# Graph and feature-attention layer with a routed feed-forward block: a change to how pair weights are copied, how the router's product is laid out, and the order of the first feed-forward steps

## The edit

1. The copies of the pair weights (APART) keep the order of their source: (source, head) with the two heads interleaved, instead of head after head. The copy now reads and writes pairs of neighbouring words. VectorE's readers, the product with the weights and the mask, read every second word instead of consecutive ones.
2. The router's product changes sides. Before, a tile of tokens was loaded as TensorE's weights (128x125) and the 16 router columns were streamed, 40 times. Now the router's weights are loaded (128x32: 16 columns that count and 16 others beside them) and 125 tokens are streamed, 20 times; tiles 0 to 3 go to four column groups of the array with the tiles innermost, tile 4 follows. The result stands as (expert, token), so ScalarE copies it to SBUF and TensorE turns it back with two transposes. A sixth DMA loads the router's extra columns.
3. The first half of the shared expert's first product for tile 0 is put ahead of those transposes, and VectorE takes it ahead of the logits.
4. In the shared expert's loop the product with CWT and EB2 is issued ahead of the wait for ScalarE's copy of the turned hidden rows, not behind it.
5. The turning of the first expert turn's tokens (`turn_tokens(0)`, `take_tokens(0)`) is moved from behind the shared expert into its last tile. On ScalarE, for tile 0, the copy of the turned rows comes before the sigmoid of tile 1.

```diff
--- before.py
+++ after.py
@@ -218,7 +218,7 @@
         QT, KT = QK[:, 0], QK[:, 1]
         PAIRW = [ARENA[0:P, s * 5000:(s + 1) * 5000].rearrange("p (s h) -> p s h", h=H) for s in range(2)]
 
-        APART = [x.rearrange("p (e n) -> p e n", e=2) for x in (EXPB[0:P, 0:2 * N], EXPB[0:P, 2 * N:4 * N], ATTRS[0:P, 0:2 * N])]
+        APART = [x.rearrange("p (n e) -> p n e", e=2) for x in (EXPB[0:P, 0:2 * N], EXPB[0:P, 2 * N:4 * N], ATTRS[0:P, 0:2 * N])]
         AGG = ZB[:, 0:KD * N].rearrange("p (k n) -> p k n", k=KD)
 
         TS = [YTFREE[0:P, s * N:(s + 1) * N] for s in range(4)]
@@ -283,7 +283,8 @@
         SB2 = ATTRS[0:P, 768:1280]
         GATEB = FREE[0:P, 2304:2320]
         SACT = FREE[0:P, 2320:2328]
-        GATEW = FREE[:, 2328:2392].rearrange("p (k e) -> p k e", k=KD)
+        GATEW = ATTRS[:, 0:(KD + 1) * NE]
+        LT = TRB[:, 1024:1024 + 2 * P]
 
 
         EWS = nc.alloc_sbuf_tensor_at("EWS", [128, S1 * EW1_WORDS + S2 * EW2_WORDS], F32, offset=offset["QK"] + 4 * 2392)
@@ -788,23 +789,43 @@
             transposes("yf", 0, Z, 2)
             ready(RV, ("yf", 0, 2, 2))
             ready(RA, ("yf", 0, 2, 3))
-            wait(gate_loaded, 16 * 5)
-            b = bank_for(RV, ("gate",))
-            for t in range(T):
+            wait(gate_loaded, 16 * 6)
+            b = bank_for(RA, ("gate",))
+            for tiles in (range(4), range(4, T)):
                 for k in range(KD):
-                    ins = pe.matmul(b[0:P, t * NE:(t + 1) * NE], YT[:, k, t * P:(t + 1) * P], GATEW[:, k, :], start=(k == 0), stop=(k == KD - 1))
-            ins.then_inc(vec_filled, 1)
+                    for t in tiles:
+                        g, n0 = t % 4, P * (t // 4)
+                        ins = pe.matmul(b[32 * g:32 * g + 2 * NE, n0:n0 + P], GATEW[:, k * NE:(k + 2) * NE], YT[:, k, t * P:(t + 1) * P],
+                                        start=(k == 0), stop=(k == KD - 1), tile_position=(0, 32 * g))
+            ins.then_inc(act_filled, 1)
+
+            def turn_tokens(b):
+                s = b % 2
+                pe.wait_ge(xg_loaded[s], 16 * (b // 2 + 1))
+                if b >= 2:
+                    pe.wait_ge(xgt_ready, b - 1)
+                for k in range(KD):
+                    ins = pe.transpose(XT_BANK[s][:, k * 128:(k + 1) * 128], XG[s][:, k * 128:(k + 1) * 128], ident[:, :])
+                ins.then_inc(xt_filled, 1)
+
+            def shared_half(t, half):
+                b = bank_for(RV, ("sh", t, half))
+                for k in range(KD):
+                    ins = pe.matmul(b[0:P, 0:NI], YT[:, k, t * P:(t + 1) * P], SW1[:, k, half * NI:(half + 1) * NI],
+                                    start=(k == 0), stop=(k == KD - 1))
+                ins.then_inc(vec_filled, 1)
 
             def shared_hidden(t):
                 for half in range(2):
-                    b = bank_for(RV, ("sh", t, half))
-                    for k in range(KD):
-                        ins = pe.matmul(b[0:P, 0:NI], YT[:, k, t * P:(t + 1) * P], SW1[:, k, half * NI:(half + 1) * NI],
-                                        start=(k == 0), stop=(k == KD - 1))
-                    ins.then_inc(vec_filled, 1)
+                    shared_half(t, half)
 
             wait(ffn_w_loaded, 16 * 3)
-            shared_hidden(0)
+            shared_half(0, 0)
+            b = bank_for(RV, ("logits",))
+            ready(RA, ("gate",))
+            pe.transpose(b[0:P, 0:128], LT[:, 0:P], ident[:, :])
+            pe.transpose(b[0:P, 128:128 + 2 * NE], LT[0:2 * NE, P:2 * P], ident[0:2 * NE, 0:2 * NE]).then_inc(vec_filled, 1)
+            shared_half(0, 1)
             shared_hidden(1)
             b = bank_for(RA, ("rank",))
             wait(picked_ready, 1)
@@ -830,24 +851,17 @@
                 for k in range(KI):
                     ins = pe.transpose(b[:, k * P:(k + 1) * P], TE[t % 2][0:P, k * 128:(k + 1) * 128], ident[0:P, 0:P])
                 ins.then_inc(act_filled, 1)
-                ready(RA, ("st", t))
                 ready(RA, ("cwt", 1))
                 b = bank_for(RV, ("so", t))
                 pe.matmul(b[0:P, :], CWT[:, t * P:(t + 1) * P], EB2, start=True, stop=False)
+                ready(RA, ("st", t))
+                if t == T - 1:
+                    turn_tokens(0)
                 for k in range(KI):
                     ins = pe.matmul(b[0:P, :], TET[t % 2][:, k * 128:k * 128 + P], SW2[:, k, :], start=False, stop=(k == KI - 1))
                 ins.then_inc(vec_filled, 1)
 
             ready(RV, ("so", T - 1))
-
-            def turn_tokens(b):
-                s = b % 2
-                pe.wait_ge(xg_loaded[s], 16 * (b // 2 + 1))
-                if b >= 2:
-                    pe.wait_ge(xgt_ready, b - 1)
-                for k in range(KD):
-                    ins = pe.transpose(XT_BANK[s][:, k * 128:(k + 1) * 128], XG[s][:, k * 128:(k + 1) * 128], ident[:, :])
-                ins.then_inc(xt_filled, 1)
 
             def turn_hidden(b):
                 pe.wait_ge(te_ready, b + 1)
@@ -891,7 +905,6 @@
                 ins.then_inc(o_filled, 1)
 
             pe.wait_ge(routed, 1)
-            turn_tokens(0)
             for b in range(TURNS + 1):
                 if b < TURNS:
                     hidden(b)
@@ -945,7 +958,9 @@
                     sp.dma_start(XAGAIN[SPLIT:P], x_rows[SPLIT:P]).then_inc(x_again, 16)
 
                     sp.wait_ge(agg_filled, GP)
-                    sp.dma_start(GATEW, A["L0_ffn_gate_w"].rearrange("(k p) n -> p k n", p=128)).then_inc(gate_loaded, 16)
+                    gate_w = A["L0_ffn_gate_w"].rearrange("(k p) n -> p k n", p=128)
+                    sp.dma_start(GATEW[:, NE:].rearrange("p (k e) -> p k e", k=KD), gate_w).then_inc(gate_loaded, 16)
+                    sp.dma_start(GATEW[:, 0:NE], gate_w[:, 0, :]).then_inc(gate_loaded, 16)
                     sp.dma_start(GATEB, A["L0_ffn_gate_b"].partition_broadcast(P)).then_inc(gate_loaded, 16)
                     sp.dma_start(SW2, A["L0_ffn_shared_w2"].rearrange("(k p) n -> p k n", p=128)).then_inc(gate_loaded, 16)
                     sp.dma_start(SB2, A["L0_ffn_shared_b2"].partition_broadcast(P)).then_inc(gate_loaded, 16)
@@ -1300,7 +1315,7 @@
                             act.wait_ge(pairw_loaded[dt % 2], 32 * (dt // 2 + 1))
                         if j >= 3:
                             wait(p_ready, 2 * (j - 3) + 2)
-                        nc.scalar.copy(APART[j % 3], PAIRW[dt % 2][:, :, 2 * hp:2 * hp + 2].rearrange("p s e -> p e s")).then_inc(weights_apart, 1)
+                        nc.scalar.copy(APART[j % 3], PAIRW[dt % 2][:, :, 2 * hp:2 * hp + 2]).then_inc(weights_apart, 1)
 
                     weights_of_pair(0)
                     for j in range(GP + 3):
@@ -1366,6 +1381,9 @@
                     high_part(WPER * (L + 1))
             begin_form("yf", 0)
             from_column_form("yf", 0, 2)
+            b = fill_of(("gate",))
+            nc.scalar.copy(LT[:, 0:P], b[:, 0:P])
+            nc.scalar.copy(LT[0:2 * NE, P:2 * P], b[0:2 * NE, P:2 * P]).then_inc(act_drained, 1)
             wait(logits_ready, 1)
             nc.scalar.activation(LOGIT, LOGIT, ACT.Exp).then_inc(gate_exp, 1)
             def load_tokens(b):
@@ -1422,9 +1440,12 @@
                                EW2[:, bass.ds(slot, 1), :, :].rearrange("p s k n -> p s (k n)")).then_inc(ew2b_ready, 1)
 
             for t in range(T):
+                if t == 0:
+                    shared_turned(t)
                 if t + 1 < T:
                     shared_sigmoid(t + 1)
-                shared_turned(t)
+                if t:
+                    shared_turned(t)
                 if t == 1:
                     act.wait_ge(routed, 1)
                     act.wait_ge(mx_ready, 1)
@@ -1436,8 +1457,8 @@
                     act.wait_ge(h_filled, b - 1)
                 nc.scalar.copy(XGT[b % 2], XT_BANK[b % 2][:, :]).then_inc(xgt_ready, 1)
 
+            take_tokens(0)
             act.wait_ge(vec_drained, RV.count(("so", T - 1)))
-            take_tokens(0)
             act.wait_ge(rows_placed, 16)
             load_rows(1)
             load_rows(2)
@@ -1758,7 +1779,7 @@
                         def weigh(i):
                             wait(sexp_done, i + 1)
                             wait(weights_apart, i // 2 + 1)
-                            V.tensor_tensor_reduce(out=TS[i % NTS], in0=TS[i % NTS], in1=APART[(i // 2) % 3][:, i % 2, :], scale=1.0, scalar=0.0,
+                            V.tensor_tensor_reduce(out=TS[i % NTS], in0=TS[i % NTS], in1=APART[(i // 2) % 3][:, :, i % 2], scale=1.0, scalar=0.0,
                                                    op0=ALU.mult, op1=ALU.add, accum_out=den[:, i % NTS:i % NTS + 1]).then_inc(p_ready, 1)
 
                         if j < GP:
@@ -1768,7 +1789,7 @@
                                 wait(weights_apart, j + 1)
                                 if dt == 0:
                                     wait(slots_zeroed, 16 * (TURNS + 1))
```

(26 more changed lines are left out.)

## What the kernel has to compute

```python
# graph attention (N=625, H=8, DH=64); the kernel does it densely over all 625 x 625 pairs
a  = einsum('ehd,ehd->eh', q[src], k[dst]) + dist_attn + path_attn
e  = exp(a - segment_max(a, dst)[dst])
sa = e / segment_sum(e, dst)[dst]
agg = segment_sum(v[src] * sa[:, :, None], dst)          # then Wo, norm, MLP of 2048

# feed-forward (I=384, E=16, K=2)
h = xf @ shared_w1 + shared_b1                            # 512 -> 768
z = swiglu5(h, shared_act) @ shared_w2 + shared_b2
w, idx = top_k(softmax(xf @ gate_w + gate_b), 2)          # gate_w: 512 x 16
w = w / sum(w)
y = sum over the two chosen experts of w * expert(xf)     # expert_w1, swiglu5, expert_w2
out = x + y + z
```

## Where the time went without the edit

| | before |
|---|---|
| median of 3 runs | 1152.09 us (1148.75 to 1152.48) |
| the profiled execution's own time | 1143.89 us |
| span in its profile | 1142.0 us |
| PE busy | 1016.0 us (89%) |
| DVE busy | 681.2 us (60%) |
| ACT busy | 562.8 us (49%) |
| POOL busy | 278.9 us (24%) |
| mean granted TensorE clock | 0.975 |

### One profiled run, no edit

How to read it: one execution, slowest core, us unless ns; L and a number is a source line. 1 busy time by engine, 2 the same in 40 slices (tenths; PEclk the granted TensorE clock), 3 DMA queues, 4 the chain that set the end, 5 groups by cost and what they waited for, 6 DMA issues and landing times.

```text
span 1142.0 us, 15877 instructions
## 1 busy us (share of the span) xinstructions
PE 1016.0 (89%) x5993; PEld 757.4 (66%) x5993; DVE 681.2 (60%) x1282; ACT 562.8 (49%) x915; POOL 278.9 (24%) x237
## 2 busy tenths in 40 slices
PE   2989978799999998799999778789999988999894
PEld 2966557788887655698889556569887643444341
DVE  7766767776674676745344688766445462344244
ACT  2467535432345763463323799936440112666571
POOL 6103000144544454454420243300000050000004
PEclk9999999899999999999999899999999789999997
DMA  8986201132233211223329254121420955669925
GB/s 248 260 223 224 101 1 38 38 76 75 51 92 76 39 2 2 39 49 84 88 65 233 69 150 115 46 70 44 146 72 3 407 150 181 217 198 359 375 92 163
DMA packets 97482, 141.68 MB, mean 124 GB/s; under 512 B 47379, under 2 KB 47501, under 8 KB 96783
## 3 DMA queue, kind: packets, MB, share of 16 engines
q1 hardware_dynamic: 38798, 84.03, 21.4%
q0 software_dynamic: 49568, 40.52, 16.0%
q10 hardware_dynamic: 9042, 16.13, 4.4%
HBM read 111.57 MB, written 28.88 MB: 123 GB/s over the span
## 4 chain that ended last, share of the span: by engine, by line
PE 60%; DVE 16%; ACT 13%; issue 5%; DMA 2%; POOL 1%; SPq 1%; ACTq 1%; POOLq 0%; DVEq 0%
PE bank L490 17%; PE bank L775 14%; PE bank L479 5%; PE bank L875 5%; PE bank L562 2%; PE bank L889 2%; ACT EXPB L1303 2%; PE bank L802 2%; DVE WLOW L1520 2%; PE bank L588 2%; DMA EWS<-in_L_ffn_expert_w_dram 1%; PE bank L838 1%; ACT TRB L1316 1%; PE bank L642 1%; ACT EXPB L1264 1%
## 5 line engine op out<-in xcount | busy, mean ns | idle before, releaser
L1055 POOL DMA_INDIRECT pair_table<-ATTRS,idx x80 | 168.4, 2105 | 291.7 <-DMA pair_table<-ATTRS,idx 187.9
L490 PE MATMUL bank<-YHIGH,WHIGH 128*128 128x314 f32 (+1 forms) x576 | 181.5, 315 | 12.0 <-DVE YLOW L1514 5.5
L490 PE MATMUL bank<-YHIGH,WLOW 128*128 128x314 f32 (+1 forms) x576 | 178.2, 309 | 0.0
L490 PE MATMUL bank<-YLOW,WHIGH 128*128 128x314 f32 (+1 forms) x576 | 178.2, 309 | 0.0
L490 PEld LDWEIGHTS bank<-YHIGH,WHIGH 128*128 128x128 f32 x576 | 110.8, 192 | 16.4 <-issue 11.1
L490 PEld LDWEIGHTS bank<-YLOW,WHIGH 128*128 128x128 f32 x576 | 110.5, 192 | 0.2
L490 PEld LDWEIGHTS bank<-YHIGH,WLOW 128*128 128x128 f32 x576 | 110.4, 192 | 0.0
L1340 ACT ACTIVATE ARENA<-bank,COLS 128x314 f32<-128x314 f32 (+1 forms) x96 | 49.7, 522 | 121.3 <-PE bank L490 121.3
L875 PE MATMUL bank<-EWS,ZB 128*64 x288 | 99.8, 490 | 2.1 <-ACT EW1B L1413 1.3
L775 PE MATMUL bank<-WHIGH,HTHIGH 128*125 128x512 f32 x240 | 95.5, 398 | 0.0
L775 PE MATMUL bank<-WHIGH,HTLOW 128*125 128x512 f32 x240 | 94.6, 394 | 0.0
(11 more groups left out here) (338 smaller groups left out, 2165.7 us busy)
## 6 DMA issues: line engine op xcount, KB each, us to landing
EWS<-in_L_ffn_expert_w_dram SPq DMA_DIRECT2D x16, 1536.0 KB, 13.2
W<-in_L_mix_W_dram SPq DMA_DIRECT2D x16, 1024.0 KB, 5.2
EWS<-in_L_ffn_expert_w_dram SPq DMA_DIRECT2D x16, 768.0 KB, 14.6
pair_table<-zero POOLq DMA_DIRECT2D x5, 2441.4 KB, 42.2
ARENA<-pair_table POOLq DMA_DIRECT2D x5, 2187.5 KB, 12.2
W<-in_L_gnn_W_dram SPq DMA_DIRECT2D x8, 1024.0 KB, 5.1
YT<-turn_rows ACTq DMA_DIRECT2D x34, 194.0 KB, 5.8
slot_in<-zero POOLq DMA_DIRECT2D x18, 256.0 KB, 4.0
```

The costliest lines, as they stand in the source:

```text
L490: ins = pe.matmul(b[:, 0:n], Wp[:, w, k, m * 128:(m + 1) * 128], X[:, k, n0:n0 + n], start=(k == 0 and i == 0), stop=(k == KD - 1 and i == 2))
L1055: pool.indirect_dma_start(out=pair_table[:, :], out_offset=bass.IndirectOffsetOnAxis(ap=idx[:, j:j + 1], axis=0), in_=VC[:, j, :], in_offs ...
```

## On the chip

New time over old: 0.9771, so faster.

The changed kernel takes 1124.83 us (median of 4 runs, 1122.42 to 1126.95) against 1151.59 us for the kernel before beside it. The ratio is 0.9771, with a 95% interval of 0.9744 to 0.9798: faster, by 27 us, where 19 were forecast. The two profiled executions differ by less, 1142.0 - 1122.1 = 19.9 us of span, because that of the kernel before (1143.89 us) was shorter than its timed runs beside it. In the later runs the kernel before took 1149.87 us (19 runs, 1145.39 to 1153.67), 25 us over the changed one.

A forecast was written before the change was run, and what follows sets the result against it. ScalarE was taken to bound the graph attention, the router's product to lie on the chain. Terms 12 + 4 + 2 + 1 = 19 us, from 1152 to 1133 us, range 1121 to 1145, with 0.93 for faster by over 0.3%.

The forecast's parts named there:

- ScalarE bounded the attention: Graph attention: ScalarE busy all 20.00 us; its step falls from 4.92 to no less than 4.3 us, 12 us over 20 steps.
- Why the copy is faster: ScalarE's pair-weight copy: neighbouring words read at nearly the contiguous rate, about 1.25 us instead of 2.40.
- VectorE would not suffer: Graph attention: VectorE's step stays at 3.9 us although its products read every second word of the pair weights.
- The strongest way to a slower kernel: Attention: VectorE's 0.81 us products take twice as long, its step 5.5 us; 12 us lost, 1159 us; slower given 0.03.
- The router's product, 4 us: Router: 40 matmuls in 8.55 us become twenty, some 4 us, plus 0.5 for two transposes back; 4 us gained.
- its three terms for this stage: Router and shared expert: 4 us from the router's product, 2 from covered copies, 1 from the first tokens' turn.
- The covered waits and the first tokens' turn: Shared expert: ScalarE's 0.48 us copy covered in five tiles, 2 us; first tokens' turn and copy off the chain, 1 us.

## Afterwards

### Why the prediction was right in its direction and range, and short by 8 us

**Main cause.** Two things made the kernel faster. ScalarE's copy of the pair weights, which set the pace of the graph attention, went from 2.54 to 1.36 us, and the attention from 108.9 to 98.3 us. And the stage of the router and the shared expert went from 70.6 to 56.8 us, because the router's product itself became shorter, waits were covered, and TensorE spent 4 us at half clock instead of 22. With the interleaved copy alone the kernel took 1137.04 us instead of 1149.87, and its stage 10.6 us less. With the new form of the router's product alone (and half a shared product ahead of its transposes) the kernel took 1144.03 us and the stage 8.9 us less; with the order changes alone it took 1143.99 us and the stage 6.2 us less. Together the two gave 13.8 us and not 15.1, because 1.3 of the 8.9 us came from a second stretch at half clock that was shorter in that execution, and the order changes take that stretch away altogether.

**ScalarE bounded the attention: right.** It was forecast that the copy would fall to about 1.25 us, that VectorE and TensorE would then take over, and that a step would not go under 4.3 us. The copy took 1.36 us, VectorE was busy 18.76 of 20 us, and the steps came 4.38 us apart; 10.6 us were gained where 12 were forecast. The size was off because 0.6 us was counted in all 20 steps: the first steps, among which VectorE and ScalarE also split weights for TensorE, did not shorten (from the first scores to the fifth copy 18.2 us before and 18.9 after), and the other 15 gained 0.70 each.

**Why the copy is faster: only half right.** The prediction put it down to reads of neighbouring pairs. A copy that read pairs and wrote them 2500 bytes apart in turn took 2.44 us, nearly the old 2.54. So reads far apart with contiguous writes are slow, reads in pairs with writes far apart are slow, and only pairs read and a contiguous result together give 1.36 us. The Trainium skill, "SBUF — State Buffer", section "Door 1: The DMA port swizzle", says that each access that crosses to a new 16-byte line pays, and that two hits in a line reach full bandwidth; the runs agree with it if it is applied to what is written as well as to what is read, which the prediction did not do. Here the change keeps neighbours together on both sides, so the term came out all the same.

**VectorE would not suffer: right.** The strongest way to a slower kernel was that VectorE's products with the weights take twice as long on every second word. They took 0.816 us after 0.814. (That case was put at 1159 us, with 5 us won back behind the attention; the prediction's own sum has 7 there, which makes it 1157.) VectorE's mask, which reads one head's weights, took 0.65 to 1.05 us in four of its five executions and 0.49 us in most of those before, but the layout does not explain this. In all eight profiles the mask took 0.47 to 0.49 us, in either layout, when GpSimd's division did not run beside it. It took 0.95 to 1.05 us in nine of the eleven times that the division did, three of them with consecutive words. The faster steps put the two side by side more often.

**The router's product, 4 us: under-sized.** The product fell from 8.55 to 3.31 us, nearly all of it at half clock in both kernels, which with the transposes back (0.3 us of the chain) is 4.9 us. It was not a matter of fewer products, as the prediction had it with 40 and 20: there are 20 in both kernels. The old form loaded 125 columns of weights to stream 16 columns, the new one loads 32 and streams 125, for four tiles side by side. How much of the gain is owed to each of these was not tried.

**TensorE's clock: missing from the sum.** This is the step that failed. The prediction took the products behind the router at their old durations, and its three terms for this stage make 7 us where 13.8 were measured. Before, the granted clock was 0.50 from 886 to 902 us and from 920 to 926. So the four products of the shared expert's first layer behind the router took 13.31 us, and the first products of its second layer 2.06 and 4.81; in the changed kernel, at 1.00, the same work takes 10.71, 1.05 and 2.77. That is 2.6 + 3.0 = 5.6 us. The size varies between executions: in a kernel in which only the attention's copy was altered, this stage took 68.7 us instead of 70.6, with the same instructions and shorter stretches at half clock, which leaves 3.7 us.

The first stretch begins at a pause of nearly 3 us ahead of the router and was prolonged by the router's narrow product. With wide products first the clock was back at 1.00 after 4 us, and the old product, put behind them, ended with the clock falling again. The second follows a pause of 2.04 us, in which TensorE waited for ScalarE's copy of the shared expert's first turned (transposed) hidden rows, which stood behind a sigmoid. With these two swapped and nothing else changed, the pause was 0.56 us, the clock stayed at 1.00, and the part of the stage behind it took 37.4 us, after 41.1 in the kernel before and 39.8 in the kernel with only the attention's copy altered. So this exchange of two instructions, for which the prediction had no term, was worth 2.4 to 3.7 us. That a pause of 2 us always costs the clock is not shown: in the changed kernel one of 1.84 us did not, and one of 2.77 us ahead of the MLP did so in four of eight profiles.

**The rest.** The covered waits and the first tokens' turn were forecast at 3 us. With them added to the swap, the part of the stage behind the first turned rows took 34.9 us instead of 37.4, so they gave 2.5. The expert turns behind began 21.4 us earlier and took 184.2 us instead of 182.7, so nearly all of the gain reached the end. The timed runs differ by 27 us, the two stages by 24.4, and the three parts measured singly give 12.8 + 5.8 + 5.9 = 24.5 us. The interval of the measured ratio reaches from 23 to 29 us, so the rest may be scatter. The measured time lies 4 us inside the lower end of the forecast's range, but nothing in the forecast stood for the clock; that the range reached so far was its width and no foresight.

### What to carry to other kernels

Look at the granted clock around every wait of TensorE, not only at the wait: here a pause of 2 us cost up to 3 us more in the products behind it, and a product of few streamed columns slowed the products behind it too. Look in more than one profile, because a pause at one place brought the clock down in some executions and not in others. If one operand is narrow, try it as the weights and stream the wide one. For a copy on ScalarE that reorders, try to keep neighbouring elements together both where it reads and where it writes; here the reader on VectorE took the interleaved form at no cost. And before an instruction that got slower is put down to its operands, see what ran beside it.

### What the runs showed of the hardware that was not expected

- ScalarE, 1250 words per partition from SBUF to SBUF: 1.36 us with pairs of words read 32 bytes apart and written contiguously; 2.54 us with single words read 32 bytes apart and written contiguously; 2.44 us with pairs read and single words written 2500 bytes apart in turn.
- VectorE's product with an accumulated sum took 0.81 us for 625 words whether one operand was contiguous or every second word. Its compare-and-multiply by constants took 0.47 to 0.49 us in either layout while GpSimd's division did not run beside it (29 executions in eight profiles), and 0.95 to 1.05 us in nine of the eleven in which it did; the other two took 0.49 and 0.65.
- TensorE's pause of 2.04 us behind the first turned rows was followed by a granted clock of 0.50 in all five profiles that have it; in the three where ScalarE's swap had cut it to 0.6 us or less the clock stayed at 1.00. A pause of 2.77 us ahead of the MLP was followed by 0.50 in four of eight profiles, and one of 1.84 us ahead of the changed kernel's expert turns was not.
- Twenty products of 125 loaded and 16 streamed columns, begun at a granted clock of 1.00, ended with it falling to 0.50 (one execution), under a DMA share of 1.03 that stood beside either level.
